# Turning the stacks of features and queries by transposing DMAs from ScalarE in place of TensorE transposes

**Profile.** How to read it: one execution, slowest core, us unless ns; L and a number is a source line. 1 busy time by engine, 2 the same in 40 slices (tenths; PEclk the granted TensorE clock), 3 DMA queues, 4 the chain that set the end, 5 groups by cost and what they waited for, 6 DMA issues and landing times.

```text
span 501.8 us, 7462 instructions; the slowest of 8 cores (493.9 to 501.8 us)
## 1 busy us (share of the span) xinstructions
PE 455.9 (91%) x2516; PEld 155.0 (31%) x2516; DVE 387.1 (77%) x527; ACT 343.1 (68%) x457; POOL 321.3 (64%) x243
## 2 busy tenths in 40 slices
PE   7688677969999999999999999999999999999981
PEld 3443332312333233333333333232323223232320
DVE  6647789988877899787887867876867767777685
ACT  6477565737766777667775777777787777777760
POOL 4845599986774969949878133565565736556730
PEclk9869899989999999999999999999999999999995
DMA  7200000001001000010100100100010000001010
GB/s 191 101 2 1 1 1 1 0 2 38 2 1 37 1 21 18 3 38 1 29 10 2 37 1 2 39 20 20 3 37 2 19 21 21 18 2 37 2 38 22
DMA packets 9518, 10.52 MB, mean 21 GB/s; under 512 B 4842, under 2 KB 9220, under 8 KB 9348
## 3 DMA queue, kind: packets, MB, share of 16 engines
q1 hardware_dynamic: 9476, 10.00, 6.7%
HBM read 6.69 MB, written 3.30 MB: 20 GB/s over the span
## 4 chain that ended last, share of the span: by engine, by line
PE 69%; DVE 14%; issue 8%; ACT 7%; DMA 1%; DVEq 0%; SPq 0%; ACTq 0%
PE turn_ps L526 43%; PE s_ps L500 13%; DVE acc_ps L901 4%; ACT p L660 4%; PE turn_ps L330 2%; PE turn_ps L521 2%; PE turn_ps L534 2%; PE acc_ps L430 2%; DVE stack L789 2%; PE turn_ps L430 1%; DVE y L776 1%; PE turn_ps L415 1%; DVE total L839 1%; PE turn_ps L467 1%; ACT fg L699 1%
## 5 line engine op out<-in xcount | busy, mean ns | idle before, releaser
L660 ACT ACTIVATE p<-s_ps 128x896 f32<-128x896 f32 x336 | 292.3, 917 | 104.4 <-PE s_ps L500 103.0
L526 PE MATMUL turn_ps<-p,h 128*64 128x448 f32 x1344 | 295.9, 558 | 0.0
L901 DVE TENSOR_TENSOR acc_ps<-acc_ps,p 128x896 f32<-128x896 f32 x203 | 222.9, 1098 | 38.2 <-ACT p L660 27.0
L1041 POOL TENSOR_TENSOR acc_pool<-acc_pool,p 128x896 f32<-128x896 f32 x56 | 117.1, 2092 | 50.8 <-ACT p L660 50.0
L526 PEld LDWEIGHTS turn_ps<-p,h 128*64 128x64 f32 x1344 | 80.6, 136 | 130.0 <-issue 127.2
L500 PE MATMUL s_ps<-fg 51*128 51x448 bf16 x672 | 100.6, 358 | 8.2 <-ACT p L660 5.4
L1026 POOL TENSOR_TENSOR y<-y,tap_out 128x448 f32<-128x448 f32 x70 | 86.7, 1239 | 24.7 <-ACT tap_out L682 18.9
L500 PEld LDWEIGHTS s_ps<-fg 51*128 51x128 bf16 x672 | 24.1, 94 | 113.7 <-ACT p L660 70.2
L1041 POOL TENSOR_TENSOR acc_pool<-p 128x896 f32<-128x896 f32 x13 | 28.2, 2172 | 43.9 <-ACT p L660 43.9
L1021 POOL TENSOR_SCALAR tap_out<-x,taps 128x448 f32<-128x448 f32 x56 | 46.8, 835 | 0.0
L1048 POOL TENSOR_TENSOR scaled<-o,rden 128x448 f32<-128x448 f32 x13 | 14.8, 1140 | 34.4 <-DMA rden<-rden_hop 34.4
(11 more groups left out here) (85 smaller groups left out, 263.6 us busy)
## 6 DMA issues: line engine op xcount, KB each, us to landing
out<-out_block SPq DMA_DIRECT2D x14, 224.0 KB, 1.9
rden<-rden_hop SPq DMA_DIRECT2D x26, 112.0 KB, 2.8
x<-in_x SPq DMA_DIRECT2D x1, 1682.0 KB, 11.8
x<-in_x SPq DMA_DIRECT2D x6, 232.0 KB, 6.4
den_hop<-den SPq DMA_DIRECT2D x26, 1.8 KB
x<-in_x SPq DMA_DIRECT2D x1, 290.0 KB, 3.6
w<-in_w SPq DMA_DIRECT2D x1, 208.0 KB, 5.2
den_spread<-den_hop SPq DMA_DIRECT2D x13, 3.5 KB, 1.6
```

The source lines that it names most:

```text
L526: mm = pe.matmul(mem.o_of(a)[ch, 0:BP], mem.h[:, q, m, ch], mem.p[:, (a * FULL + m) % SLOTS, i, :], start=(m == 0), stop=False)
L660: act.activation(mem.p[:, n % SLOTS, :, :], mem.s_ps[:, u % 2, :, 0:BP], ACT.Exp)\
L901: dve.tensor_tensor(to, before, tile, ALU.add).then_inc(s["dve_sums"], 1)
L1041: pool.tensor_tensor(mem.acc_pool[:, :, :], before, tile, ALU.add).then_inc(s["pool_sums"], 1)
```

**Old kernel.**

| | us |
|---|---|
| median of 3 runs | 511.15 (504.72 to 557.15) |
| profiled execution, its own time | 504.16 |
| its span on the slowest core | 501.8 (cores: 493.9 to 501.8) |
| TensorE matmul busy | 455.9 (91%) |
| VectorE busy | 387.1 (77%) |
| ScalarE busy | 343.1 (68%) |
| GpSimd busy | 321.3 (64%) |
| DMA queues, share of 16 engines | 7% |

**Computes.**

```python
def reference(x, k_conv, kernel_f, kernel_g, kernel_h, gamma):   # x: (32, 56, 56, 64) float32
    # depthwise 3x3 convolution, centre tap masked out, plus x
    x = conv_depthwise(x, k_conv * mask) + x
    xf = x.reshape(32, 3136, 64)
    f = einsum("bnc,cd->bnd", xf, kernel_f)      # 64 -> 8
    g = einsum("bnc,cd->bnd", xf, kernel_g)      # 64 -> 8
    h = einsum("bnc,cd->bnd", xf, kernel_h)      # 64 -> 64
    s = einsum("bnd,bmd->bnm", g, f)             # 3136 x 3136 scores for each image
    o = einsum("bnm,bmc->bnc", softmax(s, axis=-1), h)
    return gamma * o + x
```

**Change tried.** The features of the second pair (blocks 7 to 13) and the queries from block 2 on are no longer turned by TensorE into PSUM and copied from there by ScalarE (features) and VectorE (queries). ScalarE issues DMAs that transpose from `stack` to `fg`, SBUF to SBUF: two for each stack, of three and of a half 128 x 128 bf16 tile (four for the features of a block, two for its queries; 52 in all). ScalarE keeps two small copies for the blocks 7 and 13, after the DMAs have landed. The table of steps is changed too, and the waits go by the DMAs' semaphores. What comes before is still turned by TensorE.

```diff
--- before.py
+++ after.py
@@ -67,6 +67,7 @@
 SUMMED = 3 * ALL
 SLOTS = 10
+TURNED_FIRST = 2
 STACKS = BLOCKS
 PE_CONV = 1
 DVE_CONV = [0, 3, 5]
@@ -78,23 +79,19 @@
 EARLY_SUMS = [0, 0, 0, 4, 8, 11, 16]
 EXTRA_AT = 14
 FIRST_SAMPLE, FIRST_TURN = 18, 20
-ALWAYS = ("denominators", "keep_denominators", "sample", "shift", "turn_queries", "keep_queries", "invert")
+ALWAYS = ("denominators", "keep_denominators", "sample", "shift", "turn_queries", "invert")
 def steps_at(a):
-    if a < BLOCKS:
-        return {"features": 2, "keep_values": 5, "split": 5, "denominators": 9, "keep_denominators": 11,
-                "sample": 12, "shift": 13, "turn_queries": 15, "keep_queries": 16, "invert": 17,
-                "turn_features": 17, "keep_features": 20}
-    if a == BLOCKS:
-        return {"features": 2, "keep_values": 5, "split": 5, "turn_features": 9, "keep_features": 12,
-                "denominators": 13, "keep_denominators": 15, "sample": 16, "shift": 17,
-                "turn_queries": 18, "keep_queries": 19, "invert": 20}
-    return {"denominators": 4, "keep_denominators": 7, "sample": 8, "shift": 10, "turn_queries": 12,
-            "keep_queries": 13, "invert": 14}
+    if a <= BLOCKS:
+        return {"features": 2, "keep_values": 5, "split": 5, "turn_features": 12, "denominators": 9,
+                "keep_denominators": 11, "sample": 12, "shift": 13, "turn_queries": 16, "invert": 17,
+                "keep_features": 20}
+    return {"denominators": 4, "keep_denominators": 7, "sample": 8, "shift": 10, "turn_queries": 14,
+            "invert": 14}
 def feature_tiles(c):
@@ -317,6 +314,20 @@
     return s["conv_pool"], len(TAPS) * (POOL_CONV.index(B) + 1)
+def features_ready(s, B):
+
+
+    if B < BLOCKS:
+        return s["features_kept"], B + 1
+    return s["features_sent"], 16 * 2 * 2 * (B - BLOCKS + 1)
+
+
+def queries_ready(s, Q):
+    if Q < TURNED_FIRST:
+        return s["queries_kept"], Q + 1
+    return s["queries_sent"], 16 * 2 * (Q - TURNED_FIRST + 1)
+
+
 def halves(cols):
     return [(slice(STACK * i, STACK * i + STACK), slice(cols * i, cols * i + cols)) for i in range(2)]
@@ -341,7 +352,7 @@
                        x_names + " taps_loaded w_loaded gamma_loaded ident_cleared ident_set zeroed zeroed_stack "
                        "stack_set consts_set diag_set conv_dve conv_pe conv_pool products y_by_act features_done "
                        "parts rest stacked turned features_kept left_kept sample_kept h_kept "
-                       "sampled max_read shifted g_turned queries_kept scores_done exp_done pv_done dve_sums pool_sums o_copied den_done "
+                       "sampled max_read shifted g_turned queries_kept queries_sent features_sent scores_done exp_done pv_done dve_sums pool_sums o_copied den_done "
                        "den_kept den_out den_in rden_out rden_in inverted scaled out_made summed judged counted extra_done extra_kept out_stored_0 out_stored_1")
         block = ctx.enter_context(nc.Block())
         total_units = ALL * UNITS
@@ -460,7 +471,7 @@
             def sample(B, bank):
-                pe.wait_ge(s["features_kept"], B + 1)
+                pe.wait_ge(*features_ready(s, B))
                 pe.wait_ge(s["sample_kept"], 2 * (B // BLOCKS + 1))
                 for t, first in enumerate(feature_tiles(B % BLOCKS)):
                     col = B * BP + first
@@ -478,10 +489,10 @@
                 q = a // BLOCKS
                 if first:
                     if m == 0:
-                        pe.wait_ge(s["queries_kept"], a + 1)
+                        pe.wait_ge(*queries_ready(s, a))
                     if a % BLOCKS == 0:
-                        pe.wait_ge(s["features_kept"], q * BLOCKS + chunk_of(m) + 1)
+                        pe.wait_ge(*features_ready(s, q * BLOCKS + chunk_of(m)))
                         if m == FULL:
                             pe.wait_ge(s["left_kept"], 2 * (q + 1))
                 after(pe, s["exp_done"], u - 1)
@@ -512,8 +523,9 @@
                     after(pe, s["o_copied"], a - 1)
                     after(pe, s["den_kept"], a - 1)
                     if first:
-                        pe.wait_ge(s["queries_kept"], a + 1)
-                        pe.wait_ge(s["features_kept"], min(a - 1 + BLOCKS, ALL))
+                        pe.wait_ge(s["queries_kept"], TURNED_FIRST)
+                        pe.wait_ge(s["features_kept"], BLOCKS)
+                        pe.wait_ge(s["max_read"], a + 1)
                     if a == 1 and first:
                         pe.wait_ge(s["h_kept"], BLOCKS)
                 pe.wait_ge(s["exp_done"], u + 1)
@@ -568,23 +580,14 @@
                 elif step_at(a, "features", m):
                     pe.wait_ge(s["o_copied"], a)
                     features(B, bank)
-                elif step_at(a, "turn_features", m):
-
-                    if a < BLOCKS:
-                        pe.wait_ge(s["queries_kept"], Q + 1)
-                    turn_features(B, bank)
                 elif step_at(a, "denominators", m):
                     if B is not None:
                         pe.wait_ge(s["stacked"], 2 * (B + 1))
-                        if a == BLOCKS:
-                            pe.wait_ge(s["features_kept"], B + 1)
                     pe.wait_ge(s["o_copied"], a)
                     denominators(a - 1)
                 elif Q is not None and step_at(a, "sample", m):
                     pe.wait_ge(s["den_kept"], a)
                     sample(Q, bank)
-                elif Q is not None and step_at(a, "turn_queries", m):
-                    turn_queries(Q, bank)
             done = 0
             if first:
@@ -698,6 +701,44 @@
                         act.copy(mem.f_left[rows, q, cols], turned[rows, BP - LEFT:BP]).then_inc(s["left_kept"], 1)
                 act.copy(mem.fg[:, :, block_cols(B)], turned[:, 0:2 * BP].rearrange("p (k n) -> p k n", k=2))\
                     .then_inc(s["features_kept"], 1)
+
+            def turn_stack(B, k, sem):
+
+
+                tiles = feature_tiles(B % BLOCKS)
+                stack = mem.stack[:, B % STACKS, k, :, :]
+                to = mem.fg[:, k, block_cols(B)]
+                lo = max(tiles[0], 0)
+                act.dma_start_transpose(to[:, lo:lo + KT * (NT - 1)].rearrange("p (t n) -> p t n", n=KT),
+                                        stack[:, 0:2 * (NT - 1), :].rearrange("p n k -> p (n k)")).then_inc(sem, 16)
+                rest = BP - KT * (NT - 1)
+                at = 0 if lo else KT * (NT - 1)
+                act.dma_start_transpose(to[:, at:at + rest].unsqueeze(1),
+                                        stack[KT - rest:KT, 2 * (NT - 1):2 * NT, :].rearrange("p n k -> p (n k)"))\
+                    .then_inc(sem, 16)
+
+            def turn_features(B):
+                act.wait_ge(s["stacked"], 2 * (B + 1))
+                turn_stack(B, 0, s["features_sent"])
+                turn_stack(B, 1, s["features_sent"])
+
+            def turn_queries(Q):
+                act.wait_ge(s["shifted"], Q + 1)
+                act.wait_ge(*features_ready(s, Q))
+                turn_stack(Q, 1, s["queries_sent"])
+
+            def keep_ends(B):
+
+
+                q, c = divmod(B, BLOCKS)
+                act.wait_ge(*features_ready(s, B))
+                own = mem.fg[:, 0, block_cols(B)]
+                if c == 0:
+                    for rows, cols in halves(SAMPLE):
+                        act.copy(mem.f_sample[rows, q, cols], own[rows, 0:SAMPLE]).then_inc(s["sample_kept"], 1)
+                else:
+                    for rows, cols in halves(LEFT):
+                        act.copy(mem.f_left[rows, q, cols], own[rows, BP - LEFT:BP]).then_inc(s["left_kept"], 1)
             def keep_values(B, made):
@@ -753,8 +794,12 @@
                     keep_o(a - 1)
                 elif step_at(a, "keep_values", m):
                     keep_values(prepared_in(a), mem.prep_of(a))
-                elif step_at(a, "keep_features", m):
-                    keep_features(prepared_in(a), mem.prep_of(a))
+                elif step_at(a, "turn_features", m):
+                    turn_features(prepared_in(a))
+                elif step_at(a, "keep_features", m) and prepared_in(a) % BLOCKS in (0, BLOCKS - 1):
+                    keep_ends(prepared_in(a))
+                elif query_in(a) is not None and step_at(a, "turn_queries", m):
+                    turn_queries(query_in(a))
                 if first and extra_in(a, m) is not None:
                     keep_extra(extra_in(a, m), u)
             keep_o(LAST)
@@ -794,9 +839,10 @@
                     dve.wait_ge(s["h_kept"], B + 1)
                     if B == 0:
                         dve.wait_ge(s["stack_set"], 1)
-                    after(dve, s["turned"], B - STACKS + 1)
+                    after(dve, s["turned"], min(B - STACKS + 1, BLOCKS))
                     if B >= STACKS:
-                        dve.wait_ge(s["g_turned"], B - STACKS + 1)
```

(4 more changed lines are left out.)

**Estimate beforehand.** TensorE and ScalarE were taken to bound each other, with two score buffers. On 504.5 us, +31 of issuing, -10 hidden and -16 of removed turns gave +5: 510 us likeliest, 494 to 530.

**Effect.** Run time went up by 7.5%.

| | before | after |
|---|---|---|
| median, us | 504.5 to 504.8, by the runs beside it | 542.11 (541.61 to 543.52) |
| ratio | 1 | 1.0747 (95%: 1.0725 to 1.077) |
| span of the profiled execution, us | 501.8 | 541.9 (cores: 528.8 to 541.9) |
| mean granted clock, median of the two dies | 0.967, 0.974 | 0.945, 0.932 |

The times of the kernel before and all ratios compare fast executions: in a slow one the cores of one die show a lower granted clock, and two of the first four executions of the kernel before took 511 and 557 us. The change makes the kernel 7.5% slower, some 37 us. The page of the kernel after: its busy times, the chain of waits by engine and by line, the groups that answer to the earlier trace rows, and the last part's line on the new DMAs.

A forecast was written before the change was run, and what follows sets the result against it.

The forecast's parts named there:

- What bounds the kernel: From 120 us on, TensorE and ScalarE bound each other; a pause of either beyond about 0.4 us goes into the end.
- The price of an issue: Each of 52 transposing DMAs holds ScalarE's queue 0.35 to 1 us, 0.6 likeliest: 31 us in all.
- its worst case: ScalarE's issues take 1 us or more each with nothing hidden: 52 us, ending near 530 us or above.
- What is hidden: Issuing beside ScalarE's exponential and in 0.4 us of slack hides about 0.5 us at each of 19 places, 10 us.
- What the removal is worth: Twelve query turns at 0.3 us and seven feature turns at 1.7 us no longer delay the unit pairs: about 16 us.
- Left out: the clock: The prediction has no term for TensorE's clock level behind pauses.
- Landings off the path: Queries are issued some seven units, over 6 us, ahead of their scores, and DMA engines are idle: landings off the path.

**Why the prediction was wrong.**

The main cause: ScalarE's queue is held 1.22 to 1.26 us by each transposing DMA that it issues, 52 times, in rows of four and two between exponentials that are on the path, and behind the longer pauses TensorE ran at its lower clock level. With the same DMAs issued by SyncE, at somewhat other moments, the kernel took 490.4 us, not 542.1; and 52 such issues added to the kernel before took it from 504.5 to 544.0 us.

Step by step, of a prediction that said 510 us (494 to 530), with +31 us of issuing, -10 us hidden, -16 us of turns removed:

- **What bounds the kernel: right.** TensorE and ScalarE bound each other with two score buffers, and a pause of ScalarE goes to the end. After the change ScalarE stood 4.31 us behind a block's four issues and TensorE 3.52 us behind ScalarE.
- **The price of an issue: wrong, and this is the step that failed.** It took 0.6 us as likeliest, up from the 0.31 to 0.35 us of some plain DMAs, with 1 us as the worst. It was 1.24 us in the mean, 64.5 us in all in place of 31. An estimate by "it has more to describe" had no row behind it, and the range should have been far wider for it. Even the plain DMAs reached further: one kind in the trace of the kernel before took 0.45 to 0.58 us to issue. The sum of its worst case was taken too low as well: 52 us with nothing hidden, less 16, ends at 504.5 + 52 - 16 = 540.5 us, not near 530, and that stood outside the range. With the measured price its sum would be 504.5 + 64.5 - 10 - 16 = 543 us, close to the 542.1 measured, but by luck: the other terms were off in ways that cancel, as follows.
- **What is hidden: too small, though the number looks near.** 10 us were predicted. Putting the issues on ScalarE cost 542.1 - 490.4 = 52 us against 64.5 us of issuing, which looks like 13 us hidden. But the 52 us hold the loss by the clock too; with the 10 to 15 us that are estimated for it below, some 23 to 28 us of issuing were hidden. And this is a matter of places: with the issues one at a time, all but 9 of some 60 us were hidden (499.6 us against 490.4). The prediction charged the total with a fixed rebate for each place. In the third block, a row of four lost all but its first 0.9 us; single ones cost 0.18 us each.
- **What the removal is worth: right where nothing pauses, given away where ScalarE does.** With SyncE issuing, it was 14 us against 16 predicted, the new table of steps included. With ScalarE issuing it was 2 to 5 us: the kernel with both the issues and the old turns took 544.0 us, the changed one 542.1, and without the start, where the cores scatter by 11 us, the difference is 5 us. TensorE's transposes fit into the pauses, and where they were gone nothing else filled the time.
- **Left out: the clock.** The prediction put it at nothing. Behind pauses TensorE ran at its lower level (1.2 GHz): eight products in 3.06 us, not 1.72, at a granted clock of 0.64 over 4 us that had been 1.00 before the pause. The mean clock fell from 0.97 to between 0.93 and 0.95. In a kernel with small matmuls put into the pauses, a block with 6.8 us at the lower level took 40.3 us, and 36.9 us without on another core: half of the time at that level was lost. In query blocks 2 to 12, the changed kernel was at that level for 20.5 to 30.7 us on a core, and the kernel before not at all, so an estimate is 10 to 15 us of the 37. It isn't shown by a run: filling the pauses with small matmuls kept the clock up, wholly or in part, but ended late, and the kernels took 548.4 and 544.3 us. The Trainium skill's page "TensorE: Matmul & The Clock Gate", Part 1, says that an idle PE array falls back to 1.2 GHz and that activity brings 2.4 GHz back; the trace agrees (a granted clock of 1.00 before the pause, 0.64 over the 4 us behind it, and 1.00 over the 6 us after that).
- **Landings off the path: right.** 2.4 us from issue to landing by either queue, and the kernel was at its fastest with all of them in place.

With SyncE issuing, the queue that is busy for 1.2 us with each transposing DMA is one that the exponentials don't stand in. The Trainium skill's page "DMA: Bandwidth & Descriptors", section "Issuing engines are not separate DMA queues", says that issuing from several engines saves only the sequencer's time for starting a DMA, "which is usually small relative to the DMA itself". In these traces that time is not small: 1.24 us, beside 2.4 us from issue to landing, and which engine spent it made 52 us of difference, the clock included.

**What to carry to other kernels.**

Before work moves to DMAs, count the issues and price each kind on the queue that will issue them: with 52 transposing ones at 1.24 us, a queue with slack (SyncE, 490.4 us) and one on the path (ScalarE, 542.1 us) lie 10% apart. If a busy engine has to issue, put the issues one by one beside its instructions, not four in a row: the same 52 cost about 9 us that way and 52 us in rows. And what is taken off an engine is worth little in the time in which that engine now waits: 2 to 5 us here, not 14.

**What the runs showed of the hardware.**

- A transposing DMA holds its issuing queue for 1.2 us whether it turns three 128 x 128 bf16 tiles or half of one (medians: ScalarE 1.22 and 1.26 us in rows, 1.20 and 1.11 us one at a time, SyncE 1.20 and 1.19 us). Plain DMAs beside the query blocks of the kernel before took 0.24 to 0.58 us.
- ScalarE's issue and the activation ahead of it overlap: an issue began 0.01 us behind the start of a 0.92 us exponential, and one even 0.69 us ahead of the exponential that stands before it in the program. The next activation waits for the issue's end: it started 0.10 us behind it.
- A pause on ScalarE cost TensorE twice. Behind a wait of 3.5 us the granted clock was 0.64 over 4 us, and eight products took 3.06 us and not 1.72. With single issues, or with SyncE issuing, the granted clock stayed at 1.00 in query blocks 2 to 12.
